# Combining a tile's expert outputs in two parts, at the ends of VectorE's turns

**Profile.** How to read it: one execution, slowest core, us unless ns; L and a number is a source line. 1 busy time by engine, 2 the same in 40 slices (tenths; PEclk the granted TensorE clock), 3 DMA queues, 4 the chain that set the end, 5 groups by cost and what they waited for, 6 DMA issues and landing times. The chain is left out here.

```text
span 2307.7 us, 48690 instructions
## 1 busy us (share of the span) xinstructions
PE 2015.2 (87%) x13983; PEld 1747.0 (76%) x13983; DVE 1665.1 (72%) x4189; ACT 1456.9 (63%) x3617; POOL 868.8 (38%) x1569
## 2 busy tenths in 40 slices
PE   2899898988988998479999998899999968599997
PEld 1677777777777777358898897788889867488775
DVE  3567777767777676578888886688888857444658
ACT  2667676766767665348878886588888843245442
POOL 1343434334343432015454442254545433540505
PEclk7989999999999999689999999999999975899999
DMA  3100000000010000710000000000000011243625
GB/s 123 29 15 15 25 14 24 23 19 19 19 33 14 14 15 10 264 38 1 0 0 0 0 0 0 1 0 0 0 0 0 0 65 66 83 163 111 197 92 163
DMA packets 66377, 95.42 MB, mean 41 GB/s; under 512 B 7472, under 2 KB 56496, under 8 KB 66096
## 3 DMA queue, kind: packets, MB, share of 16 engines
q1 hardware_dynamic: 60080, 76.97, 10.3%
q0 software_dynamic: 6144, 16.79, 2.3%
HBM read 51.00 MB, written 38.54 MB: 39 GB/s over the span
## 5 line engine op out<-in xcount | busy, mean ns | idle before, releaser
L398 POOL TENSOR_SCALAR wa_prob<-wa_prob,wa_rinv 128x192 f32<-128x192 f32 x512 | 242.1, 487 | 521.7 <-DVE wa_rinv L567 521.6
L1098 ACT CAST la_pThi<-la_b_t 128x512 fp32r<-128x512 f32 x512 | 292.7, 588 | 141.9 <-PE la_b_t L1414 134.0
L1169 DVE TENSOR_TENSOR la_pTlo<-la_b_t,la_pThi 128x512 fp32r<-128x512 f32 x520 | 346.4, 683 | 43.3 <-ACT la_pThi L1098 40.5
L1037 POOL TENSOR_SCALAR la_prob<-la_prob,la_rinv,la_level 128x1024 f32<-128x1024 f32 x256 | 305.2, 1202 | 78.5 <-DVE la_rinv L1280 78.5
L1271 DVE TENSOR_REDUCE la_nmax<-la_b_s 128x1 f32<-128x1024 f32 x256 | 310.9, 1215 | 24.1 <-PE la_b_s L1403 24.1
L1414 PE MATMUL la_b_t<-la_ident,la_prob 128*128 128x128 f32 x2048 | 303.4, 277 | 11.5 <-DVE la_pTlo L1169 5.0
L1111 ACT ACTIVATE la_prob<-la_b_s,la_nmax 128x1024 f32<-128x1024 f32 x256 | 288.3, 1126 | 7.1 <-DVE la_nmax L1271 4.9
L1414 PEld LDWEIGHTS la_b_t<-la_ident,la_prob 128*128 128x128 f32 x2048 | 235.7, 141 | 62.8 <-DVE la_pTlo L1169 35.9
L1423 PE MATMUL la_b_o<-la_pThi,la_v_st 128*128 128x256 f32 x1024 | 268.9, 296 | 0.0
L1423 PE MATMUL la_b_o<-la_pTlo,la_v_st 128*128 128x256 f32 x1024 | 253.4, 281 | 0.0
L1403 PE MATMUL la_b_s<-la_khi,la_q_now 128*128 128x512 f32 x512 | 221.1, 432 | 14.0 <-ACT la_prob L1111 14.0
(11 more groups left out here) (318 smaller groups left out, 5360.1 us busy)
## 6 DMA issues: line engine op xcount, KB each, us to landing
x_sorted<-la_zeros SPq DMA_DIRECT2D x10, 1024.0 KB
ex_arena<-x_sorted SPq DMA_DIRECT2D x80, 128.0 KB, 2.3
y_sorted<-ex_arena SPq DMA_DIRECT2D x80, 128.0 KB, 1.7
ex_arena<-in_experts SPq DMA_DIRECT2D x9, 768.0 KB, 4.0
wa_xa<-in_x SPq DMA_DIRECT2D x8, 512.0 KB, 5.2
wa_v_st<-wa_v_st SPq DMA_DIRECT2D x16, 256.0 KB
wa_xr<-in_x SPq DMA_DIRECT2D x8, 512.0 KB, 3.9
x_scratch<-wa_xr SPq DMA_DIRECT2D x8, 512.0 KB, 2.7
```

The lines of the kernel that those rows point to most:

```text
L398: x = nc.gpsimd.tensor_scalar(p, p, rinv[:, r, hd:hd + 1], 1.0, ALU.mult, ALU.mult)
L1037: nc.gpsimd.tensor_scalar(p, p, rinv[:, h:h + 1], level[:, h, j:j + 1], ALU.mult, ALU.mult).then_inc(S["pn"], 1)
L1098: nc.scalar.copy(pT[0][:, 4 * j:4 * j + 4, h % 2, :], b_t[j % 2][:].rearrange("p (k n) -> p k n", k=4)).then_inc(S["thi"], 1)
L1169: return nc.vector.tensor_tensor(out, psum, hi.bitcast(F32), ALU.subtract)
```

**Old kernel.**

| | us |
|---|---|
| time, median of 3 runs (lowest to highest) | 2310.14 (2308.24 to 2311.77) |
| profiled execution, its own time | 2309.46 |
| span of its profile | 2307.7 |
| TensorE matmul busy | 2015.2 (87%) |
| VectorE busy | 1665.1 (72%) |
| ScalarE busy | 1456.9 (63%) |
| GpSimd busy | 868.8 (38%) |

**Computes.**

```python
h = silu(x @ w1.T) * (x @ w3.T)              # of each expert, and of the shared one
eo = h @ w2.T
combine = sum(one_hot(topi) * softmax(topw)) # two experts per token
moe = shared + sum_e(combine[:, e] * eo[:, e])
out = x1 + gate * (X + moe)                  # gate: one row per batch
```

**Patch.**

`combine(t)` is cut into `weigh(t)`, the two weighted additions of the gathered rows, and `close(t)`, the multiplication by the gate's row and the addition to the residual tile. Both are called at the end of VectorE's turn, behind `h_lo` and `add_shared`, where `combine` was called between `hidden` and `h_lo`. For the first batch's tiles `weigh` is called in the turn before the one that held `combine`, and `close` in that one; for the second batch's tiles both are called in the turn that held `combine`.

```diff
-        COMBINE = {SPARSE1 + 5 + 2 * t: t for t in range(NT)}
-        COMBINE.update({SHARED1 + 4 + t: NT + t for t in range(NT)})
+        WEIGH = {SPARSE1 + 4 + 2 * t: t for t in range(NT)}
+        WEIGH.update({SHARED1 + 4 + t: NT + t for t in range(NT)})
+        CLOSE = {SPARSE1 + 5 + 2 * t: t for t in range(NT)}
+        CLOSE.update({SHARED1 + 4 + t: NT + t for t in range(NT)})
...
-            def combine(t):
-
-                h, r = t // NT, t % GR
-                if t == 0:
-                    dve.wait_ge(L["row"], 16)
+            def weigh(t):
+
+                r = t % GR
                 dve.wait_ge(s_back[r], 32 * (t // GR + 1))
                 dve.wait_ge(S["yd"], t + 1)
                 for k in range(2):
                     v.scalar_tensor_tensor(out=x2[:, t, :], in0=back[:, r, k, :], scalar=top[3 - k][:, t:t + 1], in1=x2[:, t, :],
                                            op0=ALU.mult, op1=ALU.add).then_inc(S["done"], 1)
                     dve.wait_ge(S["done"], 4 * t + k + 1)
+
+            def close(t):
+
+                h = t // NT
+                if t == 0:
+                    dve.wait_ge(L["row"], 16)
                 v.tensor_tensor(x2[:, t, :], x2[:, t, :], bc[:, 0, h, :], ALU.mult).then_inc(S["done"], 1)
...
                 if n < ITEMS:
                     hidden(n)
-                if n in COMBINE:
-                    combine(COMBINE[n])
                 if 1 <= n <= ITEMS:
                     h_lo(n - 1)
                 if 2 <= n <= ITEMS + 1 and tile_of(n - 2) is not None:
                     add_shared(n - 2)
+                if n in WEIGH:
+                    weigh(WEIGH[n])
+                if n in CLOSE:
+                    close(CLOSE[n])
```

**After the run.** The edit saved 0.8% of the run time.

The changed kernel takes 2291.78 us (median of 4 runs, 2288.6 to 2295.15) against 2310.81 us before (median of 4 runs): a ratio of 0.992 with a 95% interval of 0.9902 to 0.9937.

What follows compares the result with a forecast made beforehand. TensorE was taken to set the pace, held up by VectorE every second turn, with the transfer queue next. A saving of 17.3 us less 6.6 us given back left 10.7 us: 2299 us, range 2293 to 2305 us.

Steps and rivals of the forecast that it cites:

- the mechanism of the gain: Second sparse half of the experts' stage: combination moved behind VectorE's subtraction, into its idle time, ends TensorE's hold-up every second turn.
- what the transfer queue gives back: Queue feeding experts' rows: 6.08 us cycles against 5.12 us, ten cycles lose 9.6 us, 3 hidden; about 6.6 us lost.
- What the hold-up costs: Second sparse half: turns with a combination take 3.64 us against 2.56 us; full saving 16 x 1.08 = 17.3 us.
- bare issue time: TensorE in combination turns: some issue time left uncovered behind the down product's wait for the subtraction; no separate size given.
- The cut into two parts and the place behind the subtraction: VectorE's turns: weighted additions behind the subtraction in one turn, gate multiplication and residual addition in the next; no work removed.
- the queue comes next: Once the hold-up goes, the transfer queue limits: 6.08 us per two turns, 3.74 us of it waiting for the output store.
- The end: Shared turns at the end: VectorE is the limit, both parts run in the same turn, same work; the end doesn't move.
- The slower kernel: Transfers crowd, output tile takes 5.1 us to land, queue cycles 7.5 us: about 2315 us; slower had chance 0.04.
- The range: Whole kernel: 2293 to 2305 us around 2299 us; the low end is the full saving of 17.3 us.

**Why the prediction was wrong.**

It said faster by 11 us, 2299 us with a range of 2293 to 2305 us; measured was 2291.78 us, 19 us faster. The direction and the mechanism of the gain held. The term that failed is the one for what the transfer queue gives back.

The main cause of the gain is that TensorE no longer waits in every second turn for VectorE's subtraction, which stood behind a combination of 1.9 us in VectorE's order and on which the down product waits. In the second batch's sparse stage, 39 turns went from 117.85 to 102.12 us, which is 15.73 of the 19 us.

- *What the hold-up costs: said 16 x 1.08 = 17.3 us, from one pair of turns. Held, 1.4 us low.* Without any hold-up, with each residual tile's load put one cycle later in the changed kernel's transfer queue so that it didn't wait for the store just issued, the 39 turns took 99.19 us, so the hold-up cost 117.85 - 99.19 = 18.66 us. It has two parts, of which the prediction named the second only as bare issue time. With nothing but TensorE's read of the expert's number moved out of the way, the kernel before went to 110.44 us: 7.41 us were that read, which follows the waiting product in TensorE's order and stands directly ahead of the next gate-and-up products, though it is for the turn after theirs. The other 11.25 us are in the main the wait for the subtraction itself: start to start behind the transposes of the hidden values, 16 down products came 10.7 us late in all in that run.
- *The cut into two parts and the place behind the subtraction: both were taken as one. Either does most of it.* With the combination uncut at the end of the turn the 39 turns took 103.49 us, with the cut alone at the old place 106.81 us. In the latter the subtraction came in time, but mostly only 0.28 us ahead of the down product, and the read was left bare; with the read moved as well they took 100.73 us.
- *What the transfer queue gives back: said 6.6 us, as it falls behind TensorE by 9.6 us over ten cycles, of which an estimated 3 us are hidden by rows loaded ahead. Measured 2.93 us; this is the step that failed.* The sum took one cycle of the queue between two output stores in the kernel before, 6.08 us, as the length of ten in the changed one, and had the queue fall behind by 0.96 us in each. In the changed kernel ten cycles took 5.52 us on average, from 4.70 to 6.95 us; the time from the issue of an output store to the next residual load was 3.09 us on average instead of the 3.74 us of that one cycle. So the queue fell behind by (5.52 - 5.09) x 10 = 4.3 us, not by 9.6 us, and with each residual load put one cycle later, so that the queue doesn't wait for the store just issued, the 39 turns were only 2.93 us shorter; about 1.4 us were hidden. More cycles of the kernel before would not have shown it: its ten took 6.27 us each, with 4.5 us in all in which the queue waited for TensorE and ScalarE, and from store to residual load they took 3.56 us on average. That the queue comes next was right: with one more wait in it, cycles of 7.28 us, the kernel took 2309.55 us, and the gain was gone. Why the stores landed sooner in the changed kernel (3.09 against 3.56 us) isn't settled.
- *The end: said that it doesn't move. Held.* From the last sparse block's transpose to the end it was 66.58 us before and 66.69 us after.
- *The slower kernel: said that cycles of 7.5 us would give 2315 us.* Its sum counts five pairs of turns outside the ten cycles (5.4 us) where there are six (6.5 us), which would make it 2314 us. Cycles in the changed kernel stayed at 5.52 us; lengthened to 7.28 us they gave 2309.55 us.
- *The range: too narrow below.* With 2.93 us in place of 6.6 us, and a full saving of 18.66 us, the sum would have been 2310.1 - 15.7 = 2294.4 us, inside the range. The measured 2291.78 us lies 2.6 us below that, and that it fell outside the range is chance as much as error: such a difference comes from stages that the change doesn't touch, and could have gone the other way. In the two profiled runs the changed kernel reached the 39 turns 2.58 us earlier, and over eight traces the first transpose of the experts' stage lay between 1879.1 and 1893.6 us. The range left no room for that.

**What to carry to other kernels.**

In a fixed program order, put work that nobody waits for behind the instruction that another engine waits for, and see how much lead that engine needs: more than its wait shows where register reads stand behind it. Here the subtraction had to end more than 1.5 us ahead of the gate-and-up products, not only ahead of the down product. Before counting on a gain, don't take the cycle of the next limit from one repetition in the kernel before; here one cycle of 6.08 us stood for ten that took 5.52 us. Split many of them into what the queue does and what it waits for, and give the term a range, as its transfers may land sooner or later in the changed kernel: from store to residual load took 3.56 us before and 3.09 us after. And measure the stage that was changed by its own start and end when other stages vary by more than the effect.

**What the runs showed of the hardware.**

In the kernel before, the read of a table's entry into a register of TensorE's sequencer took 0.30 to 0.32 us in 15 of the 16 turns in which it ran behind a wait. With the register operations behind it, the products that stand next in the program started 0.8 to 0.9 us after it began, though the number is for the turn after theirs. One of these turns:

```profile
L1963 PEldq TENSOR_LOAD <-ex_table x1: 300/300/300, 2187.9 to 2187.9; - x1
L1963 PEldq FUSED_REGOPS  x1: 151/151/151, 2188.3 to 2188.3; - x1
L1963 PEldq SEQ_ASSERT  x1: 18/18/18, 2188.5 to 2188.5; - x1
```

The down product there starts at 2187.44 us and the next gate-and-up products at 2188.80 us. The sequencer itself waits: in the 16 turns its first register operation for the down product starts 0.04 us behind the end of VectorE's subtraction. In turns without a wait the read costs nothing: with the residual loads put one cycle later in the transfer queue, the changed kernel had 39 turns of 2.54 us with such a read in each. The Trainium skill, in "DMA: Bandwidth & Descriptors", section "Latency and other measured facts", puts the floor of a tensor_load at about 600 ns. The trace differs: the shortest records of this read are 296 ns, and the measurement decides. In "Perfetto Trace Analysis", section "Sequencer Loop", the Trainium skill has a sequencer push engine instructions into a queue, where they wait for semaphores, and work off control instructions itself. The trace agrees in that the read's records stand on the sequencer's queue, between the down product and the next ones; the wait for the subtraction, though, held the sequencer itself, as its register operations 0.04 us behind show.

A single long wait cost more than itself. In the changed kernel with one more wait in its transfer queue, TensorE waited 2.52 us for rows until 2189.50 us, and the granted clock of the stretch from 2186 to 2198 us was 0.72, a mix of the levels of 1.2 and 2.4 GHz, where the next 10 us had 1.00. The turn that begins at 2189.50 us took 6.00 us, and its first gate-and-up pair 1.22 us instead of 0.71 us:

```profile
2189.50 0.69 PE L1935 MATMUL ex_b_x<-ex_ident,ex_arena 128*128 128x128 f32 x2 [2.52 <-DMA ex_arena<-x_sorted]
...
2191.07 1.22 PE L1987 MATMUL ex_b_gu<-ex_wxhi,ex_xThi 128*128 x2 [0.89 <-issue]
```

The two stretches (columns: stretch, its length, busy us of TensorE's matmuls and weight loads, VectorE, ScalarE and GpSimd, granted TensorE clock, share and rate of the DMA engines):

```profile
2186.00:2198.00 12.00, 8.60 (x39) 7.00 (x38) 4.15 (x11) 3.35 (x10) 1.67 (x2) 0.72 0.48 144
2198.00:2208.00 10.00, 9.99 (x63) 8.52 (x62) 7.75 (x20) 4.74 (x16) 0.00 (x0) 1.00 0.33 97
```
